# Starting the first projection without a preparation stage, and handing the first rows of three stages to the stage ahead

### What does this kernel compute?

```python
x = L0_attn_x
x = _layernorm(x + attention(x, wq, wk, wv, wo))     # causal, 32 query heads, 8 key heads of 16, rotary
x = _layernorm(x + bitlinear_ffn(x, w_fc, w_proj))   # per row: layer norm, absmax clip; weights in {-g, 0, g}, g = mean |w|
x = _layernorm(x + linear_attention(x, Wqk, Wv, Wu, Wo, ...))
x = _layernorm(x + experts(x, gate_w, w_gate_up, w_down, shared_gate_up, shared_down))  # 16 experts, top 2, one shared
```

### What does the change do?

There is no `prep` stage: its loads go to the head of `qkv0` in the order of their first use (identity, tile 0, weights in two halves, tile 1, tables, the other tiles), its casts are made in `qkv0` by ACT (`weights_high`) and DVE (`weights_low`), and the pieces of the ternary weights are sized with lag 2 instead of 1. In `attn0` the ternary pieces are loaded and turned at the units that two tables name (`LOAD_IN`, `TURN_IN`): the last piece is loaded at unit 13 and turned at unit 14, where before one piece was loaded at each unit and the last one turned after unit 15. The row maxima are turned by four small DVE transposes into 16 partitions and go out in one transfer. The first two tiles (`AHEAD = 2`) of `qkv1`, `ffn` and `lin` are split and turned in `attn0`, `attn1` and `ffn`; the buffers `x2` and `xT` are now shared by all stages. In `sparse` the copy of the next turned rows on DVE stands ahead of the low part of the hidden rows.

```diff
+LOAD_IN = {0: (0, 1), 4: (2,), 5: (3,), 6: (4,), 7: (5,), 8: (6,), 9: (7,), 10: (8, 9), 11: (10, 11), 12: (12, 13), 13: (14, 15)}
+TURN_IN = {4: (0,), 5: (1,), 6: (2,), 7: (3,), 8: (4,), 9: (5,), 10: (6, 7), 11: (8, 9), 12: (10, 11), 13: (12, 13), 14: (14, 15)}
...
+        first = b == 0
+        ahead = 0 if first else AHEAD
+        if first:
+            w_qkv = m.wprojT[:, :, :].rearrange("p k n -> p (k n)").bitcast(F32)[:, 0:KC * (D + 2 * KV)].rearrange(
+                "p (k n) -> p k n", k=KC)
+            w_o = f.sb("w_o", [P, KC, D], F32)
+            x_in = [f.sem(f"x_in{n}") for n in range(4)]
+            w_in = [f.sem(f"w_in{n}") for n in range(2)]
+            ident_in, consts_in, wo_in, ident_done, ones_done, whi_done, wlo_done = f.sems(
+                "ident_in consts_in wo_in ident_done ones_done whi_done wlo_done")
+            x_pieces = ((0, 1), (1, 2), (2, 4), (4, 8))
+            x_piece = (0, 1, 2, 2, 3, 3, 3, 3)
...
+                if first:
+                    x_rows = d["L0_attn_x"].rearrange("b (t p) n -> p (b t) n", p=P)
+                    sp.dma_start(m.consts[:, 0:P], d["consts"][:, 0:P]).then_inc(ident_in, 16)
+                    sp.dma_start(m.X[:, 0, :], x_rows[:, 0, :]).then_inc(x_in[0], 16)
+                    for half in range(2):
+                        k = slice(2 * half, 2 * half + 2)
+                        for w, at, size in (("wq", 0, D), ("wk", D, KV), ("wv", D + KV, KV)):
+                            sp.dma_start(w_qkv[:, k, at:at + size],
+                                         d[f"L0_attn_{w}"].rearrange("(k p) n -> p k n", p=P)[:, k, :]).then_inc(w_in[half], 16)
+                    sp.dma_start(m.X[:, 1, :], x_rows[:, 1, :]).then_inc(x_in[1], 16)
+                    sp.dma_start(m.consts[:, P:TABLES + 32], d["consts"][:, P:TABLES + 32]).then_inc(consts_in, 16)
+                    for n in (2, 3):
+                        at = slice(*x_pieces[n])
+                        sp.dma_start(m.X[:, at, :], x_rows[:, at, :]).then_inc(x_in[n], 16)
                     for c in range(CHUNKS):
+                        if c == 4:
+                            sp.dma_start(w_o[:, :, :], d["L0_attn_wo"].rearrange("(k p) n -> p k n", p=P)).then_inc(wo_in, 16)
+                        if c == 8:
+                            sp.dma_start(m.X[:, TB:NT, :], x_rows[:, TB:NT, :]).then_inc(m.later_in, 16)
                         after(sp, abs_done, c - 3)
...
                 def xt(t, u):
-                    pe.wait_ge(xl_done, t + 1)
-                    after(pe, xt_evac, t - 1)
+                    if t < ahead:
+                        return
+                    if first and t == 0:
+                        pe.wait_ge(ident_done, 1)
+                    pe.wait_ge(xl_done, t + 1 - ahead)
+                    after(pe, xt_evac, t - 1 - ahead)
                     transpose_parts(pe, ps_xt[u], x2[u], m).then_inc(xt_done, 1)
 
                 def proj(t, u):
-                    pe.wait_ge(xt_evac, t + 1)
+                    if first and t == 0:
+                        pe.wait_ge(wlo_done, 2)
+                    after(pe, xt_evac, t + 1 - ahead)
                     after(pe, rope_done, t)
...
+                def weights_high(t, u):
+                    if first and t == 0:
+                        for half in range(2):
+                            k = slice(2 * half, 2 * half + 2)
+                            act.wait_ge(w_in[half], 48)
+                            act.activation(m.wqkv_h[:, k, :], w_qkv[:, k, :], ACT.Copy, scale=WS).then_inc(whi_done, 1)
+                    if first and t == 4:
+                        act.wait_ge(wo_in, 16)
+                        act.activation(m.wo_h[:, :, :], w_o[:, :, :], ACT.Copy, scale=WS).then_inc(whi_done, 1)
+                    if first and t == 6:
+                        act.wait_ge(consts_in, 16)
+                        act.activation(m.masks16[:, :, :], m.masks, ACT.Copy)
+                        act.activation(m.identb[:, :], m.ident, ACT.Copy)
...
-                unrolled(TB, [(0, of(xhi)), (2, of(vals)), (2, of(qhi)), (3, of(evac)), (1, of(size))])
+                unrolled(TB, [(0, of(xhi)), (0, of(weights_high)), (2, of(vals)), (2, of(qhi)), (3, of(evac)), (2, of(size))])
...
+                def weights_low(t, u):
+                    if first and t == 0:
+                        for half in range(2):
+                            k = slice(2 * half, 2 * half + 2)
+                            dve.wait_ge(whi_done, half + 1)
+                            dve.scalar_tensor_tensor(m.wqkv_l[:, k, :], w_qkv[:, k, :], WS, m.wqkv_h[:, k, :],
+                                                     ALU.mult, ALU.subtract).then_inc(wlo_done, 1)
+                    if first and t == 4:
+                        dve.wait_ge(whi_done, 3)
+                        dve.scalar_tensor_tensor(m.wo_l[:, :, :], w_o[:, :, :], WS, m.wo_h[:, :, :], ALU.mult, ALU.subtract)
...
-        mT = [f.sb(f"mT{u}", [P, 32], F16) for u in range(2)]
+        mT = [f.sb(f"mT{u}", [32, P], F16) for u in range(2)]
...
                         act.activation(o2[t % 2][:, 0, :], m.O[:, t, :], ACT.Copy).then_inc(oh_done, 1)
+                        if ternary and t == 3:
+                            act.wait_ge(tern_done, CHUNKS)
+                            for n in range(AHEAD):
+                                act.activation(m.x2[n][:, 0, :], m.X[:, TB + n, :], ACT.Copy).then_inc(early_h, 1)
+                        if not ternary and t == 5:
+                            for n in range(AHEAD):
+                                act.wait_ge(early_q.s_clipped, n + 1)
+                                act.activation(m.x2[n][:, 0, :], early_x[n][:, :], ACT.Copy).then_inc(early_h, 1)
...
-                        after(dve, mt_in[x % 2], 64 * (x // 2))
-                        dve.transpose(mT[x % 2][:, :], top[x % 2][:, :]).then_inc(mt_done, 1)
+                        after(dve, mt_in[x % 2], 16 * (x // 2))
+                        for i in range(4):
+                            last = dve.transpose(mT[x % 2][:, 32 * i:32 * i + 32], top[x % 2][32 * i:32 * i + 32, :])
+                        last.then_inc(mt_done, 1)
...
+                        for n in range(0 if ternary else AHEAD):
+                            if t == 0:
+                                early_ln.statistics(dve, m.X[:, n, :][:, None, :], n, n)
+                            if t == 1:
+                                early_ln.normalize(dve, early_x[n][:, :], m.X[:, n, :], n, n)
+                                dve.wait_ge(early_ln.s_used, n + 1)
+                                early_q.apply(dve, early_x[n][:, :], n, n)
+                            if t == 4:
+                                dve.wait_ge(early_h, n + 1)
+                                dve.tensor_tensor(m.x2[n][:, 1, :], early_x[n][:, :], m.x2[n][:, 0, :], ALU.subtract).then_inc(early_l, 1)
...
+                        if ternary and t == 3:
+                            for n in range(AHEAD):
+                                pool.wait_ge(early_h, n + 1)
+                                pool.tensor_tensor(m.x2[n][:, 1, :], m.X[:, TB + n, :], m.x2[n][:, 0, :], ALU.subtract).then_inc(early_l, 1)
...
-                    for i in range(4):
-                        at = qt * P + 32 * i
-                        sp.dma_start(QT[3 * HD:P:64, 8 * jg:8 * jg + 8, at:at + 32],
-                                     mT[x % 2][32 * i:32 * i + 16, :]).then_inc(mt_in[x % 2], 16)
-                    if ternary and x < CHUNKS:
-                        after(sp, tern_done, x - 1)
-                        rows = ternary_rows(d, x)
-                        sp.dma_start(raw[x % 2][:, :].rearrange("p (n k) -> p n k", n=rows.shape[1]), rows).then_inc(raw_in[x % 2], 16)
-                        if x:
-                            turn(sp, x - 1)
+                    sp.dma_start(QT[3 * HD:P:64, 8 * jg:8 * jg + 8, qt * P:(qt + 1) * P], mT[x % 2][0:16, :]).then_inc(mt_in[x % 2], 16)
+                    if ternary:
+                        for c in LOAD_IN.get(x, ()):
+                            after(sp, tern_done, c - 1)
+                            rows = ternary_rows(d, c)
+                            sp.dma_start(raw[c % 2][:, :].rearrange("p (n k) -> p n k", n=rows.shape[1]), rows).then_inc(raw_in[c % 2], 16)
+                        for c in TURN_IN.get(x, ()):
+                            turn(sp, c)
                 if ternary:
-                    turn(sp, CHUNKS - 1)
                     for u in range(2):
                         sp.wait_ge(turned[u], 16 * sum(len(ternary_columns(m, c)) for c in range(u, CHUNKS, 2)))
+                for n in range(AHEAD):
+                    sp.wait_ge(early_l, n + 1)
+                    sp.dma_start_transpose(out=m.xT[n].rearrange("p a k c -> p (a k) c"),
+                                           in_=m.x2[n].rearrange("p a n -> p (a n)")).then_inc(early_in[n], 16)
+                for n in range(AHEAD):
```

(95 more changed lines are left out.)

56 lines of the change are left out of this document (36 added, 20 removed).

### What did one profiled run look like?

The page is one execution under the profiler, slowest core; times in us unless marked ns, Lnnn a source line. Parts: engine busy times, 40 slices in busy tenths (PEclk is TensorE's granted clock), DMA queues, the critical chain, the costliest instruction groups (busy, mean ns, idle before and its releaser), DMA issues. The chain is left out here.

```text
span 1827.2 us, 33299 instructions
## 1 busy us (share of the span) xinstructions
PE 1609.3 (88%) x12586; PEld 807.4 (44%) x12586; DVE 1171.8 (64%) x2012; ACT 924.6 (51%) x1624; POOL 544.4 (30%) x551
## 2 busy tenths in 40 slices
PE   3869999678899997899997999877897989999997
PEld 1523333236333333344442544444554556666564
DVE  2458899335789885799875787799442243333277
ACT  3636677425467773677763566455231343333332
POOL 1657543327000011123222212255163111111155
PEclk9979999889999998899998999899897999999999
DMA  6313321100000000466646999643061763546344
GB/s 237 107 58 60 56 51 36 24 1 2 2 2 2 2 2 24 80 123 114 116 76 201 331 356 351 211 145 113 19 126 50 247 240 110 194 157 197 117 127 138
DMA packets 175118, 210.33 MB, mean 115 GB/s; under 512 B 111610, under 2 KB 114904, under 8 KB 172784
## 3 DMA queue, kind: packets, MB, share of 16 engines
q1 hardware_dynamic: 165504, 184.87, 34.1%
q0 software_dynamic: 7344, 20.73, 4.3%
q10 hardware_dynamic: 2112, 2.62, 0.4%
HBM read 193.33 MB, written 56.40 MB: 137 GB/s over the span
## 5 line engine op out<-in xcount | busy, mean ns | idle before, releaser
L728 ACT ACTIVATE attn_prob<-attn_ps_t 128x512 f32<-128x512 f32 x576 | 312.6, 595 | 157.3 <-PE attn_ps_t L682 155.8
L752 DVE TENSOR_REDUCE attn_mx<-attn_ps_s 128x2 f32<-128x1024 f32 (+3 forms) x304 | 342.3, 1161 | 43.7 <-PE attn_ps_s L663 40.5
L2035 PE MATMUL sparse_ps_g<-wgate,sparse_xT 128*128 128x352 f16 x1128 | 185.7, 315 | 3.6 <-DVE sparse_xT L2113 3.6
L695 PE MATMUL attn_ps_o<-attn_prob,V 128*32 128x256 f32 x2304 | 175.7, 391 | 0.8 <-ACT attn_oT L736 0.8
L2035 PEld LDWEIGHTS sparse_ps_g<-wgate,sparse_xT 128*128 128x128 f16 x1128 | 105.5, 98 | 75.0 <-DVE sparse_xT L2113 24.4
L1180 PE MATMUL lin_ps_z<-arena,lin_xT 128*128 128x512 f16 x576 | 135.5, 387 | 0.9 <-DVE lin_relu L1324 0.9
L682 PE MATMUL attn_ps_t<-arena,KT 64*128 64x256 f16 x1152 | 113.0, 275 | 18.3 <-DMA arena<-attn_mT 12.5
L945 PE MATMUL ffn_ps_fc<-wfcT,ffn_xT 128*128 128x512 f16 x512 | 114.3, 382 | 14.4 <-DMA ffn_xT<-ffn_x 14.4
L955 PE MATMUL ffn_ps_y<-wprojT,ffn_hT 128*128 128x512 f16 x512 | 116.9, 388 | 7.9 <-DMA ffn_hT<-ffn_h 7.9
L2146 POOL DMA_INDIRECT xg<-x_d,token x45 | 42.5, 946 | 259.0 <-PE sparse_ps_x L2025 259.0
L663 PE MATMUL attn_ps_s<-KT,arena 64*128 64x512 f16 (+3 forms) x768 | 115.5, 336 | 2.3 <-DVE attn_mx L752 2.3
(11 more groups left out here) (294 smaller groups left out, 3103.2 us busy)
## 6 DMA issues: line engine op xcount, KB each, us to landing
wgate<-gate_d SPq DMA_DIRECT2D x47, 1408.0 KB
wdown<-down_d SPq DMA_DIRECT2D x47, 768.0 KB
lin_sp_raw<-in_L_ffn_w_gate_up_dram SPq DMA_DIRECT2D x56, 352.0 KB, 5.1
gate_d<-lin_sp_parts SPq DMA_DIRECT2D x56, 352.0 KB, 4.7
y_d<-y SPq DMA_DIRECT2D x47, 256.0 KB
down_d<-lin_sp_parts SPq DMA_DIRECT2D x42, 256.0 KB, 5.0
lin_sp_raw<-in_L_ffn_w_down_dram SPq DMA_DIRECT2D x28, 256.0 KB, 5.4
wfcT<-in_L_ffn_w_fc_dram SPq DMA_DIRECT2D x8, 512.0 KB, 4.9
```

What stands on the lines that cost most here:

```text
L695: last = pe.matmul(ps_o[32 * jj:32 * jj + 32, 256 * half:256 * half + 256], V[:, kt, 4 * jg + jj, :], prob[(2 * q + jj // 2) % 4][:, half, ...
L728: act.activation(prob[g % 4][:, par, :, :], ps_t[:, (2 * g + par) % 3, :, :], ACT.Exp, scale=HD ** -0.5).then_inc(exp_done, 1)
L752: dve.tensor_reduce(mx[x % 2][:, c, :, at:at + per], ps_s[:, 2 * (r % 2):2 * (r % 2) + 2, 0:per * n].rearrange("p e (h k) -> p e h k", k=n ...
L2035: last = pe.matmul(ps_g[u][n][rows, :], xT[u][:, a, k, rows], w, start=(k == 0 and i == 0), stop=(k == KC - 1 and i == 2), skip_group_chec ...
```

### How long did it take before?

| what | value |
|---|---|
| time, median of 3 runs | 1834.44 us (1834.43 to 1837.12) |
| the profiled execution's own time, its span | 1829.03 us, 1827.2 us |
| busy PE, DVE, ACT, POOL | 88%, 64%, 51%, 30% |
| granted TensorE clock over the span | 0.952 |

### Did it help?

The kernel now needs 2.9% less time.

The changed kernel takes 1782.89 us (median of 4 runs, 1777.66 to 1784.42) against 1834.43 us of the kernel before beside it: the ratio is 0.9706, with a 95% interval from 0.9687 to 0.9726. The predicted time was 1780 us, with 1765 to 1798 as the range. The profiled execution has a span of 1782.2 us and a granted clock of 0.959.

The account below looks back on a forecast made before the run. PE is busy for 88% of the span, so the change can pay only where PE stands still. Terms 14+15+10+5+4+4+2 = 54 us off 1834.4 give about 1780 us, 8 in 10 between 1765 and 1798.

Parts of the forecast that it names:

- The start: Kernel start: first projection at about 14 us, 17.5 us gained; casts in qkv0 may cost 3 to 4; net 14 us.
- POOL and the last ternary piece: End of attn0: PE's whole 15.3 us wait for POOL goes, with the last ternary piece loaded at unit 13.
- The head of the second projection stage: Head of qkv1, the same chain as in ffn and lin: 4 us gained by preparing first rows earlier.
- The head of the ternary feed-forward stage: Head of ffn, longest wait 12.9 us: 10 us gained, the work moved to the stage ahead costing little.
- The head of the linear attention stage: Head of lin, longest wait 6.8 us: 5 us gained, the work moved to the stage ahead costing little.
- The row maxima: Row maxima hand-overs each about 0.9 us sooner: perhaps 5 of 12.5 us gained, DVE taking back 1 or 2; 4 summed.
- The order in the sparse stage: In sparse: gain at most the 3.6 us of PE's wait, put at 2 us.
- The way to 1840 us: ACT and DMA queues loaded in qkv0, lower clock, SP delivering row maxima late: about 1840 us; chance of slower 0.02.

### Why was the prediction right, and where it was not?

The main cause of the measured 51.5 us is two changes at places where PE stood still: the pace of the ternary pieces in the first attention stage, and the start without a preparation stage. With the old pace of the ternary pieces put back the kernel took 1797.6 us instead of 1782.9, and the stage of the first batch's attention 282.8 us instead of 264.6. With the preparation stage put back it took 1790.9 us, and the first score of that stage started at 100.0 us instead of 84.3 to 86.7. Together they are 32 to 34 us by the stages, and 23 us by the medians of the whole times or 29 by their ratios.

- **The start, put at 14 us: right within about 2 us.** The first projection was put at 14 us, 17.5 us earlier than before, and ran at 15.4, which is 16.2 us earlier. The 3 to 4 us that the moved casts were to cost inside the first projection stage were not paid: from first projection to first score it takes 71.3 us before and after, and 70.7 us with the preparation stage put back (69.3 to 71.8 us in all kernels run here). Where on ACT and DVE the casts found room was not looked at.
- **POOL and the last ternary piece, put at 15.3 us: right, and a little small.** The prediction took the wait and no more. Where it comes back (14.1 us), the granted clock in the 17 us around it is 0.54, so PE also works slower behind it; the stage loses 18.2 us. The section "What's actually happening" of the Trainium skill's page "TensorE: Matmul & The Clock Gate" says that the throttled state is the default and that activity releases it; by that rule, the traces agree: in the kernel before, the clock was 0.56 in the 19 us around this wait and 1.00 in the 27 us after it.
- **The head of the second projection stage, put at 4 us: right.** From the last turn of an attention output to the first projection it is 9.3 us instead of 14.8 (8.5 to 9.7 in all profiles with the change). It was not tried by itself.
- **The head of the ternary feed-forward stage, put at 10 us: this step failed.** The prediction said that the work moves to where DVE has room and costs little. The head did give 9.6 us, but in the tail of the attention stage ahead DVE is in PE's chain: it copies the turned rows that the output product needs. Normalizing and clipping two more tiles made these copies late, PE waited 6.8 us in three places, and its clock fell after them (granted 0.89 over the tail instead of 0.97, with 4.6 us more of busy time for the same products); the tail grew by 11.4 us. With this part undone the kernel took 1781.4 us, and the tail and the head together 67.7 us instead of 68.1. DVE was busy for 27.1 of 53.0 us in that tail before, but this share was no measure of its room: the work landed between two steps of the chain.
- **The head of the linear attention stage, put at 5 us: this step failed as well.** The first product came 5.3 us sooner after the last of the stage ahead (3.8 us instead of 9.1), and then PE waited 6.8 us for the third tile, whose cast stood on ACT behind the cast of the biases and six pieces of expert weights. Before, the casts of the first two tiles went ahead of those, and the same wait of 6.8 us was for the first tile: the wait was not removed but moved two tiles on. With the pieces one tile later that wait was 0.2 us and PE was through 8.5 us sooner, and yet the stage ended when it had, 192.7 us after the last product of the stage ahead instead of 193.3: it then ended with the expert pieces, whose transfers were at 98%. That run held the pieces back itself, by 3.5 us at their end, so how much a clean gain of PE would have been worth here stays open; in the changed kernel the last piece is split 186.4 us after the last product of the stage ahead and PE's last product starts at 189.8.
- **The row maxima, put at 4 us: right in direction, nearer to 2.** PE's waits for the transfer, 12.5 us and 3.0 us in all, are gone, but its waits for DVE's maxima grew from 4.4 to 16.0 us (10.0 + 4.3 + 1.7). DVE has three more transposes of 0.20 us in each unit; that these are the reason is argued and not shown. The scores of the second attention stage take 205.8 to 206.7 us in the six profiles with the change and 207.7 in the two without it. The first attention stage, with the old pace of the ternary pieces, takes 282.8 us instead of 283.8. This was read from the stages' lengths and not tried by putting the four transfers back.
- **The order in the sparse stage, put at 2 us with 3.6 as its bound: too small, the bound was wrong.** The stage became about 7 us shorter (318.4 to 310.5 us here, with 6 us of scatter among the profiles with the new order; 311.3 us with this order alone on the kernel before, whose whole time fell by 3 to 9 us). The bound came from PE's own waits. The wait lay at the weight loads, 24.4 us in all, of which only what outlasts a product's shown end is charged to PE: the next product started 2.09 us after the first of nine down products, and 1.95 us with the new order. The section "Step-by-step: what each phase is for" of the Trainium skill's page "TensorE: Matmul & The Clock Gate" says that loads of weights are pulled ahead of running products; the trace agrees, for with the new order the first load of the next step starts at 1475.84 us, 0.21 us ahead of its product and while the down products still run, and with the old order, where it waited for the copy, at 1516.43 us, 0.01 us ahead of its product.

So the sum of 54 us came near the measured 51.5 us by luck. 15 us were counted for two heads that gave nothing, against which the start, the clock behind the long wait and the sparse stage gave some 11 us more than they were put at. By the parts of the two profiles the gain is 45.0 us; that the medians are nearer to 54 is scatter. The predicted 1780 us is right; two of its steps and the bound of a third are not.

The way to 1840 us that the prediction named did not come: the clock did not fall as PE rested less (granted 0.959 over the span instead of 0.952; in the tail of the second attention stage it fell where PE waited), the casts cost the first projection stage nothing, and PE no longer waited for the transfer of the row maxima.

### What carries over to other kernels?

In this kernel work that was moved into the stage ahead was not free, because it landed between two steps of the chain that feeds TensorE: look at the timeline of the engine that receives it, not at its share. When the first tiles of a stage are taken out, look at what stands ahead of the next tile in each engine's order, and at the stage's other limit, for the same wait can come two tiles later or at the stage's end. A stop of TensorE shorter than the overlap of its products is invisible at the products; read the weight loads, and the distance of starts, instead.

### What did the runs show of the hardware that was not expected?

- A wait as short as 1.87 us in a busy stretch was followed, under 1 us after its end, by products 0.43 us apart, which is the 1.2 GHz level, where they had been 0.21 us apart; the granted clock was 0.59 in the 6 us behind a wait of 3.94 us. The page "TensorE: Matmul & The Clock Gate" of the Trainium skill, section "Wait — 56ns, not 53.3ns?", has products of 512 columns starting 426.7 ns apart while cold and 215.7 ns when warm; the timeline agrees with both.
- Four DVE transposes of 32x32 take 0.20 us each, where one of 128x32 took 0.21 us, so an instruction on a quarter of the partitions was only 0.01 us shorter, and the four together take 0.8 us.
